# A transformer layer on one core: prologue reordered, ternary weight comparison moved from VectorE to GpSimd in pieces

## The edit

The order of the prologue is changed on TensorE, VectorE and ScalarE. TensorE computes the column sums of the query and key weights ahead of the first transposes. VectorE does the split of the query side ahead of `xh_low`, takes the sums of w1 and w3 before rope, does both sides' low rope parts (before, GpSimd did one side), and takes wv, wo and w2 after rope. The scales of wv and of the rest come from two matmuls instead of one. The ternary comparison of w1 and w3 goes to GpSimd in four pieces of 684 columns, two ahead of each of the first two `split_maxima`; that of w2 goes to GpSimd in three pieces of 512 columns at slots 4, 7 and 11 of iteration 0, its raw weights lying in `gT` instead of `probs`. TensorE computes three more score slots before the first transpose of maxima.

```diff
+DOWN_AT = (4, 7, 11)
...
-        w2_raw = late[0:HB, 2 * EC * HPAD:2 * EC * HPAD + NB * E].rearrange("p (m e) -> p m e", m=NB)
+        early = gT[:, :, :, :].rearrange("p a m t -> p (a m t)").bitcast(F32)
+        w2_raw = early[:, 0:NB * E].rearrange("p (m e) -> p m e", m=NB)
+        w2_low = early[:, NB * E:NB * E + 2 * E]
...
-            for done, value, side, part in ((cast_done, 2, 0, 0), (cast_done, 4, 1, 0), (rope_step, 2, 0, 1),
-                                            (first_rope, 14, 1, 1)):
+            for done, value, side, part in ((cast_done, 2, 0, 0), (cast_done, 4, 1, 0), (first_rope, 14, 0, 1),
+                                            (first_rope, 16, 1, 1)):
...
             # TensorE
-            for c in range(EC):
-                dense("X1T", c, 0)
-
             pe.wait_ge(qk_abs, 1)
             for c in range(EC):
                 mm = pe.matmul(o_bank[:, :], ones[:, :], raw[:, c, :], start=(c == 0), stop=(c == EC - 1))
             mm.then_inc(qk_sum_ready, 1)
+            for c in range(EC):
+                dense("X1T", c, 0)
...
-            pe.wait_ge(abs_done, 6)
-            pe.matmul(o_bank[:, 0:5], ones[:, :], abs_sums[:, 0:5], start=True, stop=True).then_inc(scale_ready, 1)
+            pe.wait_ge(wv_summed, 1)
+            pe.matmul(o_bank[:, 3:4], ones[:, :], abs_sums[:, 3:4], start=True, stop=True).then_inc(scale_ready, 1)
             pe.wait_ge(vo_split, 2)
             for h in range(2):
                 dense("V", h, 0)
-            pe.wait_ge(setup, 1)
+            pe.wait_ge(abs_done, 5)
+            pe.matmul(o_bank[:, 0:5], ones[:, :], abs_sums[:, 0:5], start=True, stop=True).then_inc(scale_ready, 1)
             for m in range(SLOTS):
                 scores(0, 0, m)
+            for m in range(3):
+                scores(0, 1, m)
             dense("MT", 0, 0)
-            for u in range(SLOTS, AHEAD):
+            for u in range(SLOTS + 3, AHEAD):
                 scores(0, u // 8, u % 8)
             iteration(0, True, True, False, False)
             pe.wait_ge(vo_split, 4)
-            pe.wait_ge(ternary, 3)
+            pe.wait_ge(ternary, 7)
...
             # ScalarE, at slot 8 of iteration 0
-                            act.wait_ge(ternary, 3)
+                            act.wait_ge(ternary, 4)
...
             # VectorE
-            for w, (rawv, dst) in enumerate(...):
...
-                dve.tensor_scalar(below[0:rows, 0:n], rawv, neg_half[0:rows, w:w + 1], None, ALU.is_lt).then_inc(setup, 1)
...
-                dve.scalar_tensor_tensor(out=dst, in0=rawv, scalar=half[0:rows, w:w + 1], in1=below[0:rows, 0:n],
-                                         op0=ALU.is_gt, op1=ALU.subtract).then_inc(ternary, 1)
...
             # GpSimd
+                    if i == 0 and t in DOWN_AT:
+                        m = 2 * DOWN_AT.index(t)
+                        compare(4 + m // 2, w2_raw[:, m:m + 2, :].rearrange("p m e -> p (m e)"), w2_low,
+                                t2[:, m:m + 2, :].rearrange("p m e -> p (m e)"), 2)
...
+            def compare(n, weights, low, out, w):
+                rows = weights.shape[0]
+                wait(pool, ternary, n)
+                pool.tensor_scalar(low, weights, neg_half[0:rows, w:w + 1], None, ALU.is_lt).then_inc(compared, 1)
+                pool.tensor_scalar(weights, weights, half[0:rows, w:w + 1], None, ALU.is_gt).then_inc(compared, 1)
+                pool.wait_ge(compared, 2 * n + 2)
+                pool.tensor_tensor(out, weights, low, ALU.subtract).then_inc(ternary, 1)
...
-            for a in range(2):
-                v = roped_even[:, 0, :] if a == 0 else raw[:, 1, :]
-                pool.wait_ge(cast_done, a + 1)
-                pool.tensor_tensor(parts[:, 0, 1, a, :], v, parts[:, 0, 0, a, :], ALU.subtract).then_inc(rope_step, 1)
-            for q in range(2):
-                split_maxima(0, q)
+            pool.wait_ge(lam_done, 3)
+            for n in range(4):
+                if n % 2 == 0 and n:
+                    split_maxima(0, n // 2 - 1)
+                compare(n, w13_raw[:, n // 2, n % 2, :], below[:, 0:HPAD], t13[:, n // 2, n % 2, :], n // 2)
+            split_maxima(0, 1)
             iteration(0, True, True, False, False)
```

More of the change, by code:

```diff
@@ L259, in build @@
         w13_raw = late[:, 0:2 * EC * HPAD].rearrange("p (w c h) -> p w c h", w=2, c=EC)
-        w2_raw = late[0:HB, 2 * EC * HPAD:2 * EC * HPAD + NB * E].rearrange("p (m e) -> p m e", m=NB)
-        below = late[:, 2 * EC * HPAD + NB * E:2 * EC * HPAD + NB * E + NB * E]
-        raw_at = 2 * EC * HPAD + 2 * NB * E
+        below = late[:, 2 * EC * HPAD:2 * EC * HPAD + HPAD]
+        early = gT[:, :, :, :].rearrange("p a m t -> p (a m t)").bitcast(F32)
+        w2_raw = early[:, 0:NB * E].rearrange("p (m e) -> p m e", m=NB)
+        w2_low = early[:, NB * E:NB * E + 2 * E]
+        raw_at = 2 * EC * HPAD + HPAD
         wqk_raw = late[:, raw_at:raw_at + EC * 4 * P].rearrange("p (c j m) -> p c j m", c=EC, j=4)
@@ L273, in build @@
         ld_xres = sem("ld_xres")
-        ld_w = {n: sem(f"ld_{n}") for n in ("ident", "qk", "rope", "vo", "tern", "small", "pads")}
+        ld_w = {n: sem(f"ld_{n}") for n in ("ident", "qk", "rope", "vo", "w13", "w2", "small", "pads")}
         scr_written = sem("scr_written")
@@ L280, in build @@
         abs_done = sem("abs_done")
+        wv_summed = sem("wv_summed")
         scale_ready = sem("scale_ready")
@@ L295, in build @@
         attn_high = sem("attn_high")
+        compared = sem("compared")
         ternary = sem("ternary")
@@ L330, in rope_count @@
         def rope_count(b, n):
-            return ROPE * (b - 1) + 2 + n
+            return ROPE * (b - 1) + n
         def released(name, n, b):
@@ L462, in _ @@
             for w, src in enumerate((w1, w3)):
-                sp.dma_start(w13_raw[:, w], src.rearrange("(c p) h -> p c h", p=P)).then_inc(ld_w["tern"], 16)
-            sp.dma_start(w2_raw, w2.rearrange("(m p) e -> p m e", p=HB)).then_inc(ld_w["tern"], 16)
+                sp.dma_start(w13_raw[:, w], src.rearrange("(c p) h -> p c h", p=P)).then_inc(ld_w["w13"], 16)
+            sp.dma_start(w2_raw, w2.rearrange("(m p) e -> p m e", p=HB)).then_inc(ld_w["w2"], 16)
             sp.dma_start(wv_raw, wv.rearrange("(c p) e -> p c e", p=P)).then_inc(ld_w["vo"], 16)
@@ L674, in copy_raw @@
                 if b > 0:
-                    act.wait_ge(rope_step, rope_count(b, 0))
+                    wait(act, rope_step, rope_count(b, 0))
                 act.copy(raw[:, j, :], banks[BANK["QK", j]][:, :]).then_inc(pre_used, 1)
@@ L767, in _ @@
             act.activation(raw[:, 0:EC, :], wqk_raw.rearrange("p c j m -> p c (j m)"), ACT.Abs).then_inc(qk_abs, 1)
-            act.wait_ge(lam_sum, 3)
-            act.activation(lam_e[:, :], lam_s[:, :], ACT.Exp).then_inc(lam_exp, 1)
             for c in range(EC):
@@ L779, in _ @@
             act.reg_load(exp_unit, exp_scale[0:1, 0:1].bitcast(mybir.dt.int32))
+            act.wait_ge(lam_sum, 3)
+            act.activation(lam_e[:, :], lam_s[:, :], ACT.Exp).then_inc(lam_exp, 1)
             for h in range(2):
@@ L935, in _ @@
             ln_aggregate(0, 0)
[L936 to L940, removed]
             def split_high(rawv, high, n, done):
@@ L947, in split_low @@
                                          op1=ALU.subtract).then_inc(done, 1)
-            for c in range(EC):
-                xh_low(0, c)
             dve.wait_ge(ld_w["qk"], 16)
@@ L965, in _ @@
                 split_low(rawv, high, low, 2 + side, qk_split)
[L967 to L970, removed]
+                if side == 0:
+                    for c in range(EC):
+                        xh_low(0, c)
+            dve.wait_ge(ld_w["w13"], 32)
             dve.wait_ge(abs_done, 1)
[L972 to L977, removed]
             for w in range(2):
@@ L980, in _ @@
                                   apply_absolute_value=True).then_inc(abs_done, 1)
-            dve.tensor_reduce(abs_sums[0:HB, 2:3], w2_raw.rearrange("p m e -> p (m e)"), AX.X, ALU.add,
-                              apply_absolute_value=True).then_inc(abs_done, 1)
             dve.wait_ge(ld_w["rope"], 16)
@@ L998, in _ @@
                 dve.tensor_tensor(odd, even_sin, odd, ALU.add).then_inc(first_rope, 1)
-            for a in range(2):
-                v = roped_even[:, 1, :] if a == 0 else raw[:, 3, :]
-                dve.wait_ge(cast_done, 2 + a + 1)
-                dve.tensor_tensor(parts[:, 1, 1, a, :], v, parts[:, 1, 0, a, :], ALU.subtract).then_inc(first_rope, 1)
+            for side in range(2):
+                for a in range(2):
+                    v = roped_even[:, side, :] if a == 0 else raw[:, 2 * side + 1, :]
+                    dve.wait_ge(cast_done, 2 * side + a + 1)
+                    dve.tensor_tensor(parts[:, side, 1, a, :], v, parts[:, side, 0, a, :], ALU.subtract).then_inc(first_rope, 1)
+            dve.wait_ge(ld_w["small"], 32)
+            dve.wait_ge(ld_w["vo"], 32)
```

(44 more changed lines are left out.)

## The program it belongs to

```python
def attn(x):                                # 16 heads, two score maps each, HD = 8
    q, k, v = x @ Wq.T, x @ Wk.T, x @ Wv.T  # q and k rotated (rope), then split into two maps
    o1 = softmax(q1 k1^T * HD**-0.5) @ v
    o2 = softmax(q2 k2^T * HD**-0.5) @ v
    lam = exp(sum(lq1 * lk1)) - exp(sum(lq2 * lk2)) + LAMBDA_INIT
    a = o1 - lam * o2
    a = a * rsqrt(mean(a * a) + EPS) * gamma * (1 - LAMBDA_INIT)
    return a @ Wo.T

def ternary_quant(w):
    s = mean(abs(w))
    return clip(round(w / s), -1, 1) * s

def ffn(x):                                 # HIDDEN = 682
    return (silu(x @ quant(w1).T) * (x @ quant(w3).T)) @ quant(w2).T

x = x + attn(layernorm(x))
x = x + ffn(layernorm(x))
```

## Baseline

| | |
|---|---|
| median of 3 runs | 968.5 us (967.14 to 971.43) |
| the profiled execution's own time | 966.4 us |
| its span in the profile | 964.3 us |
| busy share of the span: PE, DVE, ACT, POOL | 88%, 87%, 76%, 64% |
| granted TensorE clock, mean | 0.954 of full |
| granted clock from 30 to 40, 50 to 60, 60 to 80 us | 0.50, 0.50, 0.50 |
| granted clock from 110 to 165 us | 1.00 |
| VectorE busy from 40 to 50, 50 to 60 us | 9.65, 9.96 us |
| GpSimd busy from 40 to 60 us | 0 us |

### Profiler output for the unedited kernel

How to read it: one execution, slowest core, us unless ns; L and a number is a source line. 1 busy time by engine, 2 the same in 40 slices (tenths; PEclk the granted TensorE clock), 3 DMA queues, 4 the chain that set the end, 5 groups by cost and what they waited for, 6 DMA issues and landing times. The chain is left out here.

```text
span 964.3 us, 18239 instructions
## 1 busy us (share of the span) xinstructions
PE 846.7 (88%) x6150; PEld 319.2 (33%) x6150; DVE 839.3 (87%) x1531; ACT 732.0 (76%) x1379; POOL 612.3 (64%) x1238
## 2 busy tenths in 40 slices
PE   4338998899999999999999998999999999999847
PEld 2102232233333432333333333343333333333334
DVE  4998899898999999999999999899999999996224
ACT  2106898787988898789978898889978898879603
POOL 1102776587757786688667885778658875437622
PEclk9656999999999999999999999999999999999969
DMA  6320021201220122003120122012010221000000
GB/s 199 103 72 1 3 88 51 63 2 48 87 67 2 57 88 59 21 2 106 49 68 2 57 89 77 3 56 89 24 56 2 89 68 45 3 24 1 23 22 22
DMA packets 41918, 47.93 MB, mean 50 GB/s; under 512 B 3894, under 2 KB 34402, under 8 KB 41826
## 3 DMA queue, kind: packets, MB, share of 16 engines
q1 hardware_dynamic: 41826, 46.76, 15.2%
HBM read 29.45 MB, written 17.30 MB: 48 GB/s over the span
## 5 line engine op out<-in xcount | busy, mean ns | idle before, releaser
L799 DVE TENSOR_REDUCE row_max<-bank 128x1 f32<-128x512 f32 x1024 | 644.0, 681 | 48.0 <-PE bank L524 45.3
L665 ACT ACTIVATE probs<-bank 128x512 f32<-128x512 f32 x1024 | 558.5, 599 | 85.0 <-PE bank L514 79.4
L514 PE MATMUL bank<-q_stack,k_stack 32*128 32x512 f16 x1024 | 249.6, 389 | 27.4 <-DVE row_max L799 13.6
L535 PE MATMUL o_bank<-probs,v_sb 128*17 128x512 f32 x2048 | 271.7, 603 | 1.1 <-ACT o_sb L690 1.1
L524 PE MATMUL bank<-k_stack,q_stack 32*128 32x512 f16 x1024 | 217.0, 396 | 30.4 <-DVE row_max L799 25.4
L524 PEld LDWEIGHTS bank<-k_stack,q_stack 32*128 32x128 f16 x1024 | 52.0, 91 | 266.0 <-ACT probs L665 118.3
L1132 POOL TENSOR_TENSOR o_rms<-o_ms,minus_half 128x8 f32<-128x8 f32 x64 | 106.2, 1659 | 5.0
L593 PE MATMUL bank<-x2T,t 128*114 128x512 f16 x384 | 101.8, 393 | 4.2 <-DVE x2T L850 1.5
L514 PEld LDWEIGHTS bank<-q_stack,k_stack 32*128 32x128 f16 x1024 | 64.1, 91 | 85.4 <-ACT probs L665 31.6
L1147 POOL TENSOR_TENSOR gT<-x1n,gT 114x512 f16<-114x512 f32 x48 | 55.5, 1157 | 34.8 <-ACT gT L730 34.8
L699 ACT COPY max_rows<-bank 8x512 f16<-8x512 f16 x64 | 36.6, 572 | 40.2 <-PE bank L568 39.4
(11 more groups left out here) (120 smaller groups left out, 990.6 us busy)
## 6 DMA issues: line engine op xcount, KB each, us to landing
q_stack<-stack_q SPq DMA_DIRECT2D x64, 128.0 KB, 2.2
k_stack<-stack_k SPq DMA_DIRECT2D x64, 128.0 KB, 2.3
x_pre<-in_x SPq DMA_DIRECT2D x8, 512.0 KB, 3.9
stack_q<-parts SPq DMA_DIRECT2D x8, 512.0 KB, 2.8
stack_k<-parts SPq DMA_DIRECT2D x8, 512.0 KB, 3.2
q_stack<-max_rows SPq DMA_DIRECT2D x256, 2.0 KB
x_res<-in_x SPq DMA_DIRECT2D x8, 512.0 KB, 4.1
out<-x SPq DMA_DIRECT2D x8, 512.0 KB, 3.5
```

The source lines that it names most:

```text
L514: pe.matmul(bank[:, :], k_stack[rows, q, chunk * P:chunk * P + P], q_stack[rows, q, :], start=True, stop=True).then_inc(st_ready, 1)
L535: mm = pe.matmul(o_bank[32 * slot:32 * slot + VD + 1, :], v_sb[:, b % 2, c, head, :], probs[:, q % 2, c, slot, :], start=(c == 0), stop=(c ...
L665: act.activation(probs[:, q % 2, chunk, 2 * pair + j, :], banks[BANK["ST", 16 * q + n]][:, :], ACT.Exp, scale=exp_unit).then_inc(exp_done, 1)
L799: dve.tensor_reduce(row_max[:, q % 2, m // 2, max_slot(m, j):max_slot(m, j) + 1], banks[BANK["S", 16 * q + 2 * m + j]][:, :], AX.X, ALU.ma ...
```

## On the chip

Faster: a run takes 1.3% less time than it did.

| | before | after |
|---|---|---|
| median | 967.84 us (4 runs) | 953.79 us (953.11 to 963.02, 4 runs) |
| ratio over all runs, 95% interval | | 0.9868 [0.9831, 0.9905] |
| profiled execution, its span | 966.4, 964.3 us | 953.6, 951.8 us |
| first row maximum starts | 51.33 us | 38.48 us |
| first exponential of iteration 0 starts | 76.12 us | 61.68 us |

The kernel is 14.05 us faster by the medians. In the two profiled executions the first row maximum comes 12.85 us earlier, the first exponential 14.44 us earlier and the end 12.5 us earlier. Three of the four runs after took 953.11 to 953.97 us at a mean granted clock of 0.957 to 0.959; the fourth took 963.02 us at 0.942.

What follows compares the result with a forecast made beforehand. VectorE's list was taken to bound the prologue up to the first row maximum: 8.1 + 1.8 + 2.3 + 1.8 - 1.3 - 3 = 9.7 us, with the 2.33 us gap 12.0, less 0.5, giving 957 us, range 953.5 to 962.

Steps and rivals of the forecast that it cites:

- That VectorE binds the prologue: Up to the first row maximum VectorE's list sets the time; maxima start at 51.33 us and run at their pace to 75.4.
- The comparisons, about 8.1 us: Ahead of the first row maximum VectorE loses the ternary comparisons, about 8.1 of the 9.3 us between 42.06 and 51.33.
- Contention, about 1.8 us: In the prologue, rope products took 1.64 instead of 0.68 us while GpSimd wrote low parts; about 1.8 us saved.
- The idle time: VectorE's prologue waits: 1.80 us for weight sums and 2.26 for wo go, about 3 us behind the V projection comes.
- The gap of 2.33 us, filled by the slots: Between the two runs of maxima, three score slots ahead of the first transpose fill the 2.33 us gap.
- The w2 pieces fit into the slack of iteration 0: On GpSimd in iteration 0, three pieces of w2, 3.5 us each, fit into the slack.
- Every iteration follows, so what the prologue saves the kernel saves: In the main loop, every iteration follows from the prologue's end, so the kernel saves what the prologue saves, 12.0 us in all.
- The way to a slower kernel: GpSimd comparisons at two to three normalising passes delay both maxima splits and iteration 0: about 20 us, 976 us; slower 0.04.

## Looking back

### Why the prediction was right

The prediction was 957 us, range 953.5 to 962; the kernel takes 953.79 us against 967.84 before, over all runs a ratio of 0.9868 [0.9831, 0.9905]. The sign and the mechanism were right and the gain was put too low: at the first exponential 12.0 us were forecast and 14.44 measured. That the time lies inside the range at all, 0.3 us from its lower end, is partly luck: in the profile taken with it 3.2 of the 14.4 us were lost again in the main loop, and four later runs of the same kernel had a median of 953.23 us.

**Main cause.** Before the first row maximum VectorE's instruction list was the longest chain, and the change shortens it from 51.33 to 38.48 us; the maxima then run at the same pace, and three score slots computed ahead keep VectorE supplied. The first exponential starts at 61.68 instead of 76.12 us, and the whole main loop follows it. Two parts of the change make this together. With the new order and the slots alone, comparisons still on VectorE, the kernel took 962.34 us (ratio 0.9940); with the comparisons alone moved to GpSimd it took 964.89 us (0.9954); the whole change beside them took 953.23 us (0.9843). Against 967.92 us these are gains of 5.6, 3.0 and 14.7 us: the whole is 6 us more than the sum of its two halves. At the first exponential the leads over the profile before are 6.99, 4.04 and 13.66 us, so that 2.6 of these 6 us stand in the prologue: there the comparisons alone run into the next chain, which the new order moves out of the way. The rest came in the main loop, where the profiles of the two halves show a lower granted clock (0.61 and 0.57 early in iteration 0, against 0.81 and 0.79 in the two profiles of the whole change); no run separates it further.

**That VectorE binds the prologue** was right for the whole change and only narrowly so. With the comparisons alone taken away, VectorE was ready at 44.4 us and waited 2.86 us for the first scores, behind the V projection and the load of the query stack. The new order moves both forward: the last store of the stack's parts is issued at 29.02 instead of 39.96 us, and the V projection starts at 31.94 instead of 41.09. The prediction's sum follows VectorE's list alone; that the reorder moved the first scores forward as well was luck, as far as the prediction shows.

**The comparisons, about 8.1 us** off VectorE: right. Put back into the changed kernel they held VectorE from 38.68 to 46.76 us, 8.1 us, and the first maximum moved from 39.25 to 46.76 us, 7.5 us, as the wait behind the V projection was 0.5 us shorter there.

**Contention, about 1.8 us**: right. In the kernel before, two rope products ran beside GpSimd's low parts:

```profile
32.75 1.42 POOL L1172 TENSOR_TENSOR parts<-roped_even,parts 128x512 f16<-128x512 f32 x1 [22.04 <-ACT parts L711]
33.08 1.64 DVE L993 TENSOR_TENSOR x_res<-raw,cos_sin 128x512 f32<-128x512 f32 x1
...
34.13 1.59 POOL L1172 TENSOR_TENSOR parts<-raw,parts 128x512 f16<-128x512 f32 x1
34.75 1.52 DVE L995 TENSOR_TENSOR raw<-raw,cos_sin 128x512 f32<-128x512 f32 x1
```

The products that took 1.64 and 1.52 us there take 0.68 and 0.69 us with GpSimd idle, and 1.64 and 1.52 us again in the kernel in which only the comparisons moved and GpSimd kept its low parts. In that kernel the split of wo's low part, beside a comparison on GpSimd, took 1.20 us instead of 0.75. Row maxima, which read PSUM, kept 0.60 us each with GpSimd busy 19.3 of 20 us. The Trainium skill ("SBUF — State Buffer", section "Who interferes with whom") says that a VectorE instruction with two SBUF inputs contends with a GpSimd instruction that reads SBUF, and that a reduction on trn2 does not; these durations agree.

**The idle time** was the term that was mis-sized, and makes 2.6 of the 3.15 us by which the forecast fell short at the first maximum (9.7 us forecast, 12.85 measured). The prediction counted waits of 1.80 us (for the weight sums) and 2.26 us (for wo) as gained and a new one of 3 us behind the V projection as lost, 1.06 us in all. By its own figures, 5.19 us of TensorE against 3 us of other work, that new wait would have been 2.2 us; the other work was 2.6 us in the trace after. Four more waits of VectorE's list stood in the timeline of the kernel before; three of them:

```profile
10.45 0.28 DVE L937 TENSOR_TENSOR lam_p<-lam_v 128x8 f32<-128x8 f32 x1 [3.68 <-DMA gcol<-in_gamma]
...
12.60 0.69 DVE L830 TENSOR_TENSOR xhT<-bank,xhT 128x512 f16<-128x512 f32 x1 [1.60 <-ACT xhT L670]
...
38.16 0.69 DVE L1002 TENSOR_TENSOR parts<-roped_even,parts 128x512 f16<-128x512 f32 x1 [0.68 <-ACT parts L711]
```

These three and one of 0.16 us are gone, but the wait for the weight sums is not: VectorE now reaches it earlier, and waits 4.37 us there. Set against that single wait, the four are another 1.75 us gained; and the wait behind V was 1.81 us instead of 3, since the projection took 4.21 us instead of 5.19 (granted clock 0.66 over it, against 0.53; in the second profile of the changed kernel the projection took 4.83 us and the wait was 2.44). That is 1.06 + 1.75 + 1.19 = 4.00 us, less 0.33 us of small waits (0.15 for the first scale, and 0.18 more for the identity load): 3.67 us of idle time saved. The busy part is the other 9.18 us, where 8.6 were forecast.

**The gap of 2.33 us, filled by the slots**: right in direction, wrong in what it is made of. 0.74 us are left, because a piece of comparison takes 5.6 us on GpSimd and not 4.6, so that the first split of maxima comes 2.1 us late. (From 554 ns for 256 columns a pass over 684 scales to 1.48 us and three passes to 4.4; the prediction put 1.4 and 4.6.) Without the three slots VectorE waited 4.31 us and the kernel took 956.60 us, 3.4 us more: about half of that wait is the lateness that the change itself brings (the split came 2.1 us after the 16th maximum there), the other half the old gap, and the slots pay for both.

**The w2 pieces fit into the slack of iteration 0**: right. From the first exponential, at 61.68 us, to the first normalisation of heads, at 95.94 us, the lead stayed at 14.4 to 14.5 us, while GpSimd ran all three pieces, of 4.4 us each where 3.5 were forecast.

**Every iteration follows, so what the prologue saves the kernel saves**: right but for the granted clock. In the first profile of the changed kernel the lead fell from 14.4 to 9.9 us at the start of iteration 1, where the clock was 0.53 over 18 us; the kernel before had 0.91 at that place. A second profile of the changed kernel had 1.00 there and kept 13.0 us to its last group. The loss also appeared in a kernel without any comparison on GpSimd, at a clock of 0.55. So it belongs to the execution, not to the change. Why the clock falls in one execution and not in another, and why it stays low for longer in some, is left open.

**The way to a slower kernel**, comparisons at two to three times a normalising pass, did not come: they cost 1.34 times as much per column (2.0 us for 684 columns against 0.558 for 256).

### What to carry to other kernels

Shortening the longest list of a prologue pays only down to the next chain: look for what else ends shortly before it, here a projection and a load that held the first maximum to 4.1 us of gain where 8.1 us of work had gone, and move those forward in the same change. Sum all waits of the binding engine's list, not only those beside the lines that move, since a reorder replaces most of them at once. Work handed to a slower engine needs cover on the fast one: three slots of scores ahead of the first dependent step were worth 3.4 us.

### What the runs showed of the hardware that was not expected

A comparison on GpSimd with one tensor and one scalar per partition took 2.00 us for 684 columns, more than the subtraction of two tensors behind it, 1.63 us (its output is float16, that of the comparison float32); VectorE did the same comparison over 1368 columns in 0.93 us. The Trainium skill ("GPSIMD Engine Reference", section "4.1 Engine selection") says of elementwise add, multiply and maximum that one-input work on GpSimd is roughly line-rate and two-input work about twice as slow as VectorE's; here the one-input pass, a comparison, is the slower of the two and more than four times VectorE's per column, and the measurement decides.

TensorE's granted clock fell at the same place of the program in four of six profiles, at the start of iteration 1, from 1.00 to 0.50 (2.4 to 1.2 GHz). Timeline of TensorE in the first profile of the changed kernel:

```profile
159.38 0.66 PE L546 MATMUL bank<-ident,o_sb 128*128 128x128 f32 x4 [0.84 <-DVE row_max L806]
...
159.98 0.39 PE L519 MATMUL bank<-q_stack,k_stack 32*128 32x512 f16 x1
161.42 0.60 PE L519 MATMUL bank<-q_stack,k_stack 32*128 32x512 f16 x1 [1.05 <-DVE row_max L806]
```

TensorE had waited 0.84 and 1.05 us for row maxima just before, and the same product then takes 0.60 us instead of 0.39. The kernel before has waits of 0.80 and 1.05 us at the same place and the same fall; the clock was back after 3.4 us there, and after 17 us here. The length of these waits does not decide it: the second profile of the changed kernel has 1.24 and 1.05 us, and its clock stayed at 1.00 and the product at 0.39 us. Between executions of one kernel this alone is some 4.5 us, more than the comparisons alone gave (3.0 us) and not far from what the new order with the slots gave (5.6 us).
